# Splitting, normalising and statistics moved off VectorE, turns overlapped, and both ends rewritten, in an early-fusion transformer layer

## The diff under test

- The low parts of activations (`lo_1`, `lo_2`, `x_lo`) leave VectorE. The high parts are stored negated; TensorE adds identity times that to the transposed values still in PSUM (`low_1`, `low_2`, `x_low`), and ScalarE copies the rest out.
- `norm_1` and `norm_2` run on ScalarE; GpSimd makes their bias. The group norm's sums come from accumulating ScalarE copies (`Square` and `Identity`, 12 a turn in place of 3 copies), and six `bn_stats` and the `moments` on VectorE go.
- The residual is copied from `hid` to `hid2` on ScalarE in the middle of the turn (`copy`), `add_attn` adds to it in place, and `hid` is free earlier. The embedding and the attention output now use the psF banks.
- Comparing with ties for the choice of experts takes two vector operations and a reduction of half the elements, in place of three and a reduction.
- Steps marked `late` are run one turn later: `turn_2` and its split, `norm_2`, the last picks, and the last four adds.
- Start: attention's weights alone are split before turn 0. The experts' weights come in 7 pieces in place of 4 and are split beside turn 0's rotations.
- End: 27 tiles are flushed instead of 28, and they are chosen inside the last turn instead of after it.
- All order tables are new. Of the diff, its core (the tables in part):

```diff
-FLUSH_TILES = 28
+FLUSH_TILES = 27
+FLUSH_SLOTS = 28
...
-FFN_PIECES = 4
+FFN_PIECES = 7
...
-    up.0  project.0  project.1  up.1  project.2  project.3  g_turn.0  project.4  x_in.0  project.5  project.6
-    project.7  project.8  up.2  project.9  down.0  project.10  project.11  project.12  project.13  score.0.0  up.3
-    score.0.1  score.1.0  project.14  score.1.1  project.15  score.2.0  mix.0.0  g_turn.1  score.2.1  mix.0.1  pos
-    score.3.0  down.1  score.3.1  score.4.0  mix.1.0  mix.1.1  score.4.1  score.5.0  score.5.1  mix.2.0  gate_in.0
-    mix.2.1  g_turn.2  gate_in.1  down.2  gate_in.2  g_turn.3  x_in.1  head_sums  embed.0  up.4  down.3  up.5
-    attn_out.0  attn_out.1  embed.1  g_turn.4  g_turn.5  down.4  down.5  turn_2  turn_1
+    project.0  project.1  turn_2.late  project.2  project.3  low_2.late  project.4  project.5  up.0  project.6
+    project.7  up.1  project.8  project.9  project.10  project.11  project.12  project.13  score.0.0  g_turn.0
+    score.0.1  score.1.0  x_in.0  score.1.1  project.14  x_low.0  score.2.0  project.15  up.2  mix.0.0  g_turn.1
+    score.2.1  mix.0.1  down.0  up.3  score.3.0  score.3.1  mix.1.0  down.1  g_turn.2  score.4.0  mix.1.1  pos
+    score.4.1  score.5.0  down.2  score.5.1  gate_in.0  g_turn.3  mix.2.0  mix.2.1  x_in.1  gate_in.1  head_sums
+    x_low.1  gate_in.2  up.4  embed.0  embed.1  g_turn.4  up.5  attn_out.0  attn_out.1  down.3  turn_1  down.4
+    g_turn.5  low_1  down.5
...
+    lo_1.late  norm_2.late  change.0  scaled.5.late  change.1  hi_2.late  change.2  change.3  lo_2.late  change.4
+    change.5  half.0  logits.0  change.6  change.7  logits.1  half.1  change.8  change.9  tanh.0  exp  value.0
+    value.1  change.10  g_copy.0  change.11  x_hi.0  x_lo.0  tanh.1  value.2  value.3  half.2  g_copy.1  retained.0
+    half.3  tanh.2  g_copy.2  retained.1  tanh.3  scaled.2  copy  g_copy.3  retained.2  x_hi.1  x_lo.1  half.4
+    scale_a.0  gate_tanh.0  gate_tanh.1  scale_b.0  scale_b.1  scale_a.1  tanh.4  scale_b.2  scale_a.2  gate_tanh.2
+    g_copy.4  half.5  norm_1  tanh.5  scaled.3  hi_1  scaled.4  g_copy.5
...
+    pick.38.late  pick.39.late  pick.40.late  pick.41.late  pick.42.late  cos.0  sin.0  cos.1  sin.1  pick.43.late
+    cos.2  sin.2  cos.3  sin.3  cos.4  pick.0  cos.5  prod.0  sin.4  clip_e.0  sin.5  clip_o.0  cos.6  pick.1  cos.7
...
+    pick.30  pick.31  gate_mul.2  pick.32  tokens.1  stats_1  prod.5  pick.33  add_attn.0  pick.34  clip_e.5  pick.35
+    add_attn.1  clip_o.5  pick.36  lin.5  stats_2  glu.5  pick.37
...
+    rstd_2.late  add.3.late  by_sin.0  by_sin.1  by_sin.2  by_sin.3  add.4.late  by_sin.4  by_sin.5  add.5.late
+    by_sin.6  by_sin.7  by_sin.8  by_sin.9  add.6.late  by_sin.10  by_sin.11  scatter.0  scatter.1  add.0  scatter.2
+    gn_rstd  add.1  scatter.3  scatter.4  gated.0  gated.1  gated.2  scatter.5  scatter.6  rstd_1  scatter.7  add.2
...
+def turn_of(step, u):
+
+    return u - 1 if step in LATE else u
...
+            turn(3)
+            with eng.Fori(4, PAIRS - 1) as p:
                 turn(p)
             turn(PAIRS - 1)
             turn(LAST)
+            turn(LAST + 1)
...
-                sp.wait_ge(s_wiped, 1)
-                for k, first in enumerate(BIASES):
-                    sp.dma_start(bias_f[0:1, first:first + I], a["b_13"][0:I, k // 4, k % 4:k % 4 + 1].rearrange("i o -> o i"),
-                                 allow_slow_non_contiguous=True).then_inc(s_bias, 16)
                 const(s_attn_const, gn[:, GN_IN, :], a["gn_wb"])
                 const(s_attn_const, rot_tab[:, :, :], a["c_rot"])
+                const(s_attn_const, heads64[:, :], a["c_heads"])
+                const(s_attn_const, w_o[:, :, :], a["w_o"])
+                sp.wait_ge(s_set, SET_BIAS)
+                const(s_mask, mask[:, :, :], a["c_mask"])
...
-                nc.scalar.activation(dst, stage[stage_of(i)][:, 0:hi - lo], ACT.Copy).then_inc(s_whi, 1)
-
-            for i in range(ATTN_PIECES + FFN_STAGES):
+                nc.scalar.activation(dst, stage[stage_of(i)][:, 0:hi - lo], ACT.Copy, scale=-1.0).then_inc(s_whi, 1)
...
+            def beside(name, n, *_):
+
+                if name == "change":
+                    split_piece(ATTN_PIECES + n)
...
+                for i in range(ATTN_PIECES + 2 * H, 2 * len(PIECES)):
...
+            def normalise(p, src, dst, mv, rstd, s_rstd, s_done):
+
+                act.wait_ge(s_rstd, nth(2, p, 1))
+                for c in range(CH):
+                    nc.scalar.activation(dst[:, c, 0:D], src[:, c, :], ACT.Identity, bias=mv[:, c, 0:1],
+                                         scale=rstd[:, c:c + 1]).then_inc(s_done, 1)
+
+            def norm_1(p):
+                if later(p):
+                    act.wait_ge(s_pv, nth(H, p, -1))
+                normalise(p, hid, normed, mv1, rstd1, s_rstd1, s_norm1)
+
+            def copy(p):
+
+                act.wait_ge(s_hid, nth(4, p, 3))
+                act.wait_ge(s_txt, 32 * nth(1, p, 0))
+                if later(p):
+                    act.wait_ge(s_store, 64 * p)
+                nc.scalar.activation(hid2[:, :, :], hid[:, :, :], ACT.Copy).then_inc(s_copy, 1)
+
+            def norm_2(p):
+                if later(p):
+                    act.wait_ge(s_scat, scattered(p - 1))
+                normalise(p, hid2, x2row, mv2, rstd2, s_rstd2, s_norm2)
...
-                nc.scalar.activation(ret(c), psA[:, 3 - c % 2, 0:TT], ACT.Copy).then_inc(s_ret, 1)
+                if c == 0 and later(p):
+                    act.wait_ge(s_gnsum, nth(1, p, -1))
+                for b in range(2):
+                    t = slice(b * T, (b + 1) * T)
+                    nc.scalar.activation(gate(c)[:, t], psA[:, 3 - c % 2, t], ACT.Square,
+                                         accum_out=sums[:, 2 * c + b, 1:2]).then_inc(s_ret, 1)
+                    nc.scalar.activation(ret(c)[:, t], psA[:, 3 - c % 2, t], ACT.Identity,
+                                         accum_out=sums[:, 2 * c + b, 0:1]).then_inc(s_ret, 1)
...
+            def lo_1(p):
+
+                act.wait_ge(s_x1low, nth(2, p, 0))
+                nc.scalar.activation(x1A_lo[:, :], psA[:, 2, 0:TT], ACT.Copy, scale=-1.0).then_inc(s_x1lo, 1)
+                act.wait_ge(s_x1low, nth(2, p, 1))
+                nc.scalar.activation(x1B[DB:P, :], psA[0:DB, 3, 0:TT], ACT.Copy, scale=-1.0).then_inc(s_x1lo, 1)
...
-                nc.vector.tensor_copy(tail[:, :], heads[:, RUN, 0:E]).then_inc(s_tail, 1)
-                for k in range(PICKS_ALL, PICKS):
-                    choose_tiles(LAST, FLUSH, k).then_inc(s_top, 1)
-
-            hid4 = hid[:, :, :].rearrange("p (b k) d -> p b k d", k=2)
-
-            def tokens(p):
-                dve.wait_ge(s_tok, nth(1, p, 0))
-                if later(p):
-                    dve.wait_ge(s_hid2, nth(2, p, -1))
-                nc.vector.tensor_tensor(hid4[:, :, 0, :], psA[:, 2:4, 0:D],
-                                        embed[:, 0:1, :].to_broadcast([P, 2, D]), ALU.add).then_inc(s_hid, 1)
-                nc.vector.tensor_tensor(hid4[0:IMG_ROWS1, :, 1, :], psA[0:IMG_ROWS1, 2:4, D:2 * D],
-                                        embed[0:IMG_ROWS1, 1:2, :].to_broadcast([IMG_ROWS1, 2, D]),
-                                        ALU.add).then_inc(s_hid, 1)
+                pass
...
-            def moments(p, k):
-
-                dve.wait_ge(s_gn, nth(GN_OPS, p, 2 * HVC + k - 1))
-                if k == 0:
-                    nc.vector.memset(gn[:, GN_RSTD, :], EPS)
-                    for i in range(2 * HVC):
-                        ins = nc.vector.bn_aggr(rmv[:, i, :], rbn[:, i, :])
-                elif k == 1:
-                    ins = nc.vector.tensor_tensor(gn[:, GN_T, :], rmv[:, :, 0], rmv[:, :, 0], ALU.mult)
-                else:
-                    ins = nc.vector.tensor_tensor(rmv[:, :, 1], rmv[:, :, 1], gn[:, GN_T, :], ALU.add)
-                ins.then_inc(s_gn, 1)
...
-                nc.vector.tensor_tensor(hid2[:, 2 * b:2 * b + 2, :],
-                                        psA[:, b, 0:2 * D].rearrange("p (k d) -> p k d", k=2),
-                                        hid[:, 2 * b:2 * b + 2, :], ALU.add).then_inc(s_hid2, 1)
+                if b == 0:
+                    dve.wait_ge(s_copy, nth(1, p, 0))
+                rows = hid2[:, 2 * b:2 * b + 2, :]
+                nc.vector.tensor_tensor(rows, psF[:, 2 + b, 0:2 * D].rearrange("p (k d) -> p k d", k=2), rows,
+                                        ALU.add).then_inc(s_hid2, 1)
...
-                both = cmp[:, 0:2 * CH * n * n].rearrange("p (c i two j) -> p c i two j", i=n, two=2, j=n)
+                over = cmp[:, 0:CH * n * n].rearrange("p (c i j) -> p c i j", i=n, j=n)
                 if k == 0:
-                    return nc.vector.tensor_tensor(both[:, :, :, 0, :], other, own, ALU.is_gt)
+                    return nc.vector.tensor_tensor(over, other, own, ALU.subtract)
                 if k == 1:
```

(144 more changed lines are left out.)

299 lines of the change are left out of this document (148 added, 151 removed).

## The computation

```python
def reference(x, txt, ...):
    h = _L0_tok_ref(x, W, b, class_token, pos_embed)       # patches @ W.T + b, class token, positions
    h = jnp.concatenate([h, txt], axis=1)                  # (64, 229, 192)
    h = h + _L0_attn_ref(_layernorm(h), Wq, Wk, Wv, Wg, Wo, gn_weight, gn_bias)
    h = h + _L0_ffn_ref(_layernorm(h), gate_w, gate_b, W1, B1, W3, B3, W2, B2, Ws1, Bs1, Ws3, Bs3, Ws2, Bs2)
    return h

# attention: Q, K rotated; scores * DQK**-0.5 * decay; out = scores @ V; group norm per head over (64, T)
#            g = (g - mean) / sqrt(var + 1e-5) * gn_weight + gn_bias;  (g * silu(x @ Wg)) @ Wo
# ffn:       softmax gate, best 2 of 4 groups by the sum of two, then best 2 experts; w = softmax score
#            g = swiglu((x @ W1 + B1) * (x @ W3 + B3));  y = g @ W2 + B2;  out = sum_e w_e * y_e + shared
```

## Where the time went without the edit

| | |
|---|---|
| median of 3 runs | 2737.72 us (2737.16 to 2738.69) |
| the profiled execution | 2736.07 us, its span 2734.3 us |
| mean granted TensorE clock | 0.898 of full speed |
| busy, share of the span | TensorE 83%, VectorE 70%, GpSimd 47%, ScalarE 45% |
| rotations finished (12 a turn) from 1000 to 1800 us | 128, so a turn takes 800 / 128 * 12 = 75.0 us |
| first rotation's copy by ScalarE (turn 0) starts | 70.84 us |

### Its profile

The page is one execution under the profiler, slowest core; times in us unless marked ns, Lnnn a source line. Parts: engine busy times, 40 slices in busy tenths (PEclk is TensorE's granted clock), DMA queues, the critical chain, the costliest instruction groups (busy, mean ns, idle before and its releaser), DMA issues. The chain is left out here.

```text
span 2734.3 us, 49937 instructions
## 1 busy us (share of the span) xinstructions
PE 2271.6 (83%) x12626; PEld 2008.4 (73%) x12626; DVE 1917.1 (70%) x5964; ACT 1234.1 (45%) x2672; POOL 1289.2 (47%) x1091
## 2 busy tenths in 40 slices
PE   1779888888888888888898888888898888887464
PEld 1668777777787777777787787777787777776353
DVE  4567777777777777777777777777777777776331
ACT  2334445444455445444455444444455445443132
POOL 0234455544544455554544455544544455554223
PEclk6889999999999999999999999999999999998576
DMA  5301222222122222222122222222122222211222
GB/s 148 90 18 51 47 52 56 54 56 55 31 50 51 52 46 56 54 56 55 33 48 51 51 46 56 54 56 55 32 49 51 52 46 56 54 39 38 52 48 28
DMA packets 162209, 141.54 MB, mean 52 GB/s; under 512 B 20756, under 2 KB 155349, under 8 KB 162166
## 3 DMA queue, kind: packets, MB, share of 16 engines
q1 hardware_dynamic: 114310, 89.95, 11.8%
q0 software_dynamic: 47856, 51.08, 11.1%
HBM read 78.66 MB, written 66.01 MB: 53 GB/s over the span
## 5 line engine op out<-in xcount | busy, mean ns | idle before, releaser
L760 POOL TENSOR_TENSOR swap<-swap,rot_tab 128x458 f32<-128x458 f32 x384 | 440.3, 1183 | 370.1 <-ACT swap L855 365.2
L802 POOL DMA_INDIRECT out<-hb,tile_id x217 | 352.6, 1625 | 383.0 <-DMA out<-hb,tile_id 246.2
L791 POOL DMA_INDIRECT slots<-x2row,index x254 | 250.5, 986 | 500.0 <-DVE heads L1333 383.4
L1106 DVE TENSOR_TENSOR qk<-qk,swap 128x458 f32<-128x458 f32 x384 | 274.3, 721 | 36.9 <-POOL swap L760 33.0
L1099 DVE TENSOR_TENSOR qk<-psA,rot_tab 128x458 f32<-128x458 f32 x384 | 239.9, 631 | 62.3 <-ACT swap L855 59.6
L854 ACT ACTIVATE swap<-psA 64x458 f32<-64x458 f32 x384 | 211.8, 552 | 157.3 <-DVE qk L1106 118.2
L1482 PE MATMUL psA<-w_tok,patch 128*128 128x192 f32 (+1 forms) x1536 | 264.7, 329 | 12.5 <-DMA patch<-in_patches 12.5
L1482 PEld LDWEIGHTS psA<-w_tok,patch 128*128 128x128 f32 (+1 forms) x1536 | 250.1, 178 | 12.5 <-issue 12.5
L1444 PE MATMUL psA<-x1A_hi,wA_hi 128*128 128x458 f32 x480 | 203.9, 425 | 39.3 <-DMA w_o<-in_w_o 32.6
L1378 DVE TENSOR_TENSOR hb<-psF,hb 128x384 f32<-128x384 f32 x202 | 105.6, 523 | 186.3 <-ACT hb L932 148.1
L1531 PE MATMUL psA<-qk 128*128 128x229 f32 x768 | 224.5, 374 | 1.9
(11 more groups left out here) (229 smaller groups left out, 5966.2 us busy)
## 6 DMA issues: line engine op xcount, KB each, us to landing
patch<-in_patches SPq DMA_DIRECT2D x32, 1176.0 KB, 6.3
xt<-slots SPq DMA_DIRECT2D x245, 100.5 KB, 5.1
out<-hid SPq DMA_DIRECT2D x64, 96.0 KB
out<-hid SPq DMA_DIRECT2D x64, 75.8 KB
slots<-x2row,index POOLq DMA_INDIRECT x254
slots<-in_c_fill SPq DMA_DIRECT2D x36, 100.5 KB, 2.5
out<-hb,tile_id POOLq DMA_INDIRECT x217, 3.7
hid<-in_txt SPq DMA_DIRECT2D x64, 24.0 KB
```

The source lines that it names most:

```text
L760: nc.gpsimd.tensor_tensor(s, s, rot_tab[:, k:k + 1, :].to_broadcast([P, 2, T]), ALU.mult).then_inc(s_sin, 1)
L791: nc.gpsimd.indirect_dma_start(slots, bass.IndirectOffsetOnAxis(ap=index[:, slot, c:c + 1], axis=0), x2row[:, c, :], None).then_inc(s_scat ...
L802: nc.gpsimd.indirect_dma_start(out_rows, bass.IndirectOffsetOnAxis(ap=tokens_of[:, j:j + 1], axis=0), hb[:, buffer_of(p, g), j % 2, :], No ...
L1106: nc.vector.tensor_tensor(qk[:, n, :], qk[:, n, :], swap[:, n % 2, :], ALU.add).then_inc(s_rot, 1)
```

## Expected

The prediction took TensorE to bound the kernel in the steady turns. Turns -60, start -15 and end -28 summed to -103 us, giving 2635 us, range 2575 to 2700.

## On the chip

Faster: a run takes 3.5% less time than it did.

The changed kernel takes 2641.22 us (median; 2640.78 to 2641.72). Beside runs of the kernel before on the same chip (2738.2 us) the ratio is 0.9645, 95% interval 0.9628 to 0.9662: faster by about 97 us.

A forecast was written before the change was run, and what follows sets the result against it.

The forecast's parts named there:

- -60 for the turns: Steady turns: a turn was to fall from 75.0 to 73 us, which over 30 turns gives -60 us.
- -43 for the two ends: Start and end of the kernel together: -15 us at the start and -28 us at the end.
- That TensorE bounds the turns: Steady turns: TensorE, busy 715.0 of 800 us at clock 0.93, was taken to bound the kernel.
- The 75.0 us: Length of a steady turn before the change, in which TensorE was said to idle about 8.0 us.
- 48.2 us were to go: TensorE's wait before the second norm's transposes, 48.2 us in 32 turns, was to end, since these run late, behind projections.
- perhaps a third: TensorE's wait before the first norm's transposes: of 44.1 us perhaps a third was to go.
- The serial path of the split: Split through ScalarE, TensorE, ScalarE: with shared psF banks it might hold TensorE 4.5 us a turn more, +135 us; slower 0.10.
- The added work: Per turn: TensorE gets about eight wide matmuls, 1.7 us; ScalarE some 12 us more; VectorE loses about 11 of 57 us.
- Faster VectorE work should shorten the remaining waits: Steady turns: lighter VectorE work was to shorten TensorE's remaining waits a little; no size of its own.
- Fewer pauses should raise the clock: Steady turns: fewer TensorE pauses were to raise the granted clock from 0.93; no size given.
- The start, -15 forecast: Start: the 32.6 us wait for the last constants shrinks, but turn 0 takes on splits and the mask must arrive: -15 us.
- The end, -28 forecast: End: one flush tile less gives -4 us; about 24 of the 29.6 us between last turn's and flush's adds should go.

## Afterwards

### Why the prediction was right, and where its terms were off

The prediction gave 2635 us and faster with a chance of 0.87; the kernel takes 2641.2. That the sum came so close was luck, because its terms erred in opposite ways: -60 for the turns, where -89.4 was measured, and -43 for the two ends, where -5.5 was.

**The main cause.** The time comes from the turns: 76.8 us before, 73.9 after. Two things had to come together, the second norm one turn late and the work moved off VectorE; in the orders tried, neither won anything without the other. With the second norm put back into its own turn and all else kept, a turn took 78.7 us and the kernel 2796.6 us, 1.020 of the time before. With the norm late but low parts, norms and group norm statistics back on VectorE, a turn took 77.1 us and the kernel 2739.6 us, 1.001 of it. Together they give 0.9645. With the low parts alone back on VectorE it was 75.2 us and 2690.0 us. Both of the first two kernels kept the four late adds, the residual's early copy and the fewer operations for ties: these were not enough alone, and what they add to the whole was not measured.

**That TensorE bounds the turns** held only in part. It is the busiest engine, 736.7 of 800 us after the change. But its own work did not set the turn: with the low parts back on VectorE it was busy 66.1 us a turn instead of 68.0, and the turn grew from 73.9 to 75.2 us, since it waited longer for others. Per turn of the change itself, its busy time went from 68.6 to 68.0 us (715.0 * 76.8 / 800 and 736.7 * 73.9 / 800), its idle time from 8.2 to 5.8: most of the gain is idle time, and the added products fit into the same busy time while the clock went from 0.93 to 0.99.

**The turn was mis-sized, before and after.** The 75.0 us came from counting rotations in a stretch of 800 us, with parts of turns at both edges. Measured from one rotation to the same one 26 turns later it is 76.8. The forecast of -2 us a turn was -2.9, and the stretch is 31 turns long.

**The waits at the end of the turn.** Before the second norm's transposes 48.2 us were to go. The wait for the norm went, but 24.4 us are left there for the bank of the experts' last product. Of the 44.1 us before the first norm's transposes "perhaps a third" was to go, and 14.4 are left, all of them in the first 160 us. Read from the code, copying the residual early frees `hid`, so that both halves of the embedding can stand before the attention output. In one turn of the changed kernel the norm is done at 1387.9 us and its transposes start at 1388.5. No run tried that copy alone. The serial path of the split, which was feared, cost TensorE little: over the whole span it waited 18.2 us for the first norm's high parts and 13.4 us for its low parts.

**The added work** was sized well. The products with the identity cost TensorE 1.9 us a turn (68.0 us busy against 66.1 with the low parts on VectorE; 1.7 forecast). ScalarE got 11.1 us a turn (37.3 to 48.3; 12 forecast), VectorE lost 10.4 (58.6 to 48.2; 11 forecast).

**"Faster VectorE work should shorten the remaining waits"** was the wrong reason for a right effect. With 15 useless reductions a turn VectorE was as busy as before, 617.4 of 800 us, and the kernel took 2642.5 us. VectorE's lighter load as such buys nothing. With the low parts back on it, though, the experts' products waited 44.0 us in 800 for them: a step that comes late in its queue delays its reader, though the engine was busy only 544.9 of 800 us. The Trainium skill, Perfetto Trace Analysis (section Tensor Engine Instruction), says that the queues of ScalarE, VectorE and GpSimd are strict FIFO; the waits here agree, as do the 20.0 us at the end, below. That those links run faster through ScalarE is measured for the low parts alone; of the norms and statistics only their sum is known (2690.0 to 2739.6 us when they went back).

**"Fewer pauses should raise the clock"** came true, 0.93 to 0.99, but is no cause by itself. When 14 useless matmuls filled the pause of the kernel before, the clock was 0.98, the added work cost nothing, and the time stayed at 2736.1 us (0.9988). In the turn looked at, the products right behind the pause took 0.34 us each in place of 0.53, but a later wait for VectorE took back what they won (5.9 to 20.4 us in 800). It goes back to GpSimd, whose adds to the output follow one another at the end of a turn: the first rotation product stood behind the last of them and started 1.8 us after its data were ready, against 0.6 without the matmuls and 0.1 in the changed kernel, which runs the last four adds one turn late. How much of the gain is due to those adds no run shows.

**The start, -15 forecast, was -2.7** up to turn 1's first rotation. Turn 0 begins 11.8 us earlier but is 9.1 longer. Once the experts' pieces are loaded beside turn 0, SyncE sends 28 fills of dummy slots (93.9 to 112.8 us) and only then the second pair's patches, and TensorE sits idle 17.1 us for them. With the fills sent after those patches that wait went, turn 1 began 17.6 us earlier, and the kernel took 2613.4 us. The first patches also came later: they are sent at 18.5 us instead of 3.1, behind the bias load, and TensorE waits 18.7 us for them instead of 12.5; no run tried that order. The prediction looked at the 32.6 us wait that the change removes, not at what was around it in the same queue.

**The end, -28 forecast, was -2.8.** One tile less gave 5.1 us (27 intervals of 4.36 us became 26 of 4.33), as said. But the gap between the last turn's last add and the first of the flush fell from 29.6 to 18.9 us only, where 24 should have gone. The changed kernel's VectorE, 2484 to 2505 us, shows why (start, duration, and in brackets the idle time before it):

```profile
2484.40 0.39 DVE L1321 TENSOR_TENSOR qk<-choose,qk 128x224 f32<-128x224 f32 x1
2504.79 0.19 DVE L1421 TENSOR_TENSOR place<-xt,qk 128x32 f32<-128x32 f32 x1 [20.00 <-DMA out<-hb,tile_id]
```

The tiles are chosen by 2484.8 us, but the next step (`fate`) waits 20.0 us until the last turn's adds have landed, and everything of the flush on VectorE stands behind it. And that last add comes later: 119.4 us after the last rotation (2501.3 - 2381.9) instead of 106.7 (2580.7 - 2474.0). The last second norm starts 46.5 us after the last rotation (2428.4 - 2381.9) instead of 40.6 (2514.6 - 2474.0), and from it to the last add lie 72.9 us instead of 66.1. This part was read from the traces; no run tried it, and why these two stretches are longer stays open.

### What to carry to other kernels

Take work off an engine's place in a chain, not off its total: fill the engine up again with useless work, and if nothing is lost, its load was never the point. A pause that is filled without gain says that another engine sets the turn: follow the next wait back through the queues, here from TensorE over VectorE to GpSimd. Two changes that are each neutral or worse alone can be worth 3.5% together, so try a part by undoing it in the finished kernel as well as by adding it to the old one. When a wait at the start is removed, look at what stands in the same DMA queue behind it.

### What the runs showed of the hardware that was not expected

- A bias load of 3456 single numbers, gathered at a stride, moves next to nothing while it runs. The windows view of the changed kernel shows it in the last three columns (granted clock, DMA share, GB/s):

```profile
8.00:19.00 11.00, 1.22 (x4) 0.93 (x4) 1.35 (x1) 0.77 (x1) 0.00 (x0) 1.00 0.10 1
19.00:29.00 10.00, 0.05 (x1) 0.05 (x1) 0.00 (x0) 0.00 (x0) 0.00 (x0) 1.00 1.06 143
```

  It now stands ahead of the patches and of the attention's third piece of weights, for which ScalarE waits 29.2 us. The Trainium skill, DMA: Bandwidth & Descriptors (section Specifications), asks for transfers of 512 B or more for line rate; the trace agrees, with 1 GB/s against 143.
- Reading the accumulator of a ScalarE copy is an instruction of its own, 0.20 to 0.21 us each (medians of its two lines in the changed kernel), 12 in a turn: about 2.4 us for the group norm's sums.
- Extra matmuls in a pause of the kernel before cost no time: with 14 of 458 columns a turn the granted clock was 0.98 instead of 0.93, and the kernel took 0.9988 of the time.
